# The last graph layer's 512-feature pass: two of four heads' scores moved from VectorE to TensorE and ScalarE

## What was changed

Heads 2 and 3 of the 512-feature pass leave VectorE. For each of them TensorE takes the gathered rows as stationary operand and the identity as moving one, so that G and T come out transposed and added in PSUM: one product of T with the identity repeated for the two slots (256 columns), and one of G for each slot (128 columns). ScalarE copies the 512 columns out of PSUM through its Relu, TensorE multiplies each of the four 128x128 blocks by a column of `att`, and VectorE copies the four results to the scores of the other heads. VectorE's three operations now take the first two heads, 128x512 elements, and ScalarE negates half of T. As the positive part of G + T comes whole on this way, the target's linear column of these heads is scaled by the slope. The ring of `larger` becomes one buffer, with a drain before it is written, in the 256-feature pass too. The order of work on TensorE becomes: columns, flips, sums.

```diff
@@ -809,13 +809,14 @@
     f, W, NP_ = F // H, F + H, len(run_rows)
     att_row, att_cols, by_pe = att
     HD, HP = H - by_pe, H // NP_
-    CH, RING, MR, WR, SR = 3, 12, 6, 6, 4
+    CH, RING, WR, SR = 3, 12, 6, 4
     chunks = [(s, min(CH, R - s)) for s in range(0, R, CH)]
     with phase(nc) as ph:
         G = ph.sb("G", [P, RING, K, W])
         T = ph.sb("T", [P, RING, W])
-        larger = ph.sb("larger", [P, MR, K, F])
-        turned = ph.sb("turned", [P, 2, K, max(by_pe, 1), P])
+        larger = ph.sb("larger", [P, K, HD * f])
+        turned = ph.sb("turned", [P, 2, max(by_pe, 1), K, P])
+        ident_k = ph.sb("ident_k", [P, K, P])
         weighed = ph.sb("weighed", [P, WR, K, W])
         state = ph.sb("state", [P, SR, W])
         bent = ph.sb("bent", [P, 2, CH, K, H])
@@ -830,6 +831,7 @@
         psum_m = ph.ps("psum_m", [P, 512])
         psum_e = ph.ps("psum_e", [P, 512])
         gathered, stored = ph.sem_ring("gathered", RING), ph.sem_ring("stored", SR)
+        have_ident = ph.sem("have_ident")
         t_ready, maxed, flipped, flat_ready, attended, taken, scored, powered, weighed_made, summed, state_made = (
             ph.sem(n) for n in ("t_ready", "maxed", "flipped", "flat_ready", "attended", "taken", "scored", "powered",
                                 "weighed_made", "summed", "state_made"))
@@ -855,16 +857,16 @@
                     act.wait_ge(gathered[r % RING], 16 * (K + 1) * (r // RING + 1))
                     if r >= 2:
                         act.wait_ge(maxed, r - 1)
-                    act.activation(minus_t[:, r % 2, 0:F].rearrange("p (h f) -> p h f", h=H),
-                                   T[:, r % RING, :].rearrange("p (h g) -> p h g", h=H)[:, :, 0:f], ACT.Copy,
+                    act.activation(minus_t[:, r % 2, 0:HD * f].rearrange("p (h f) -> p h f", h=HD),
+                                   T[:, r % RING, :].rearrange("p (h g) -> p h g", h=H)[:, 0:HD, 0:f], ACT.Copy,
                                    scale=-1.0).then_inc(t_ready, 1)
 
                 def flatten(r):
                     act.wait_ge(flipped, r + 1)
                     if r >= 2:
                         act.wait_ge(attended, r - 1)
-                    act.activation(turned[:, r % 2].rearrange("p k h e -> p (k h e)"), psum_m[:, 0:K * by_pe * P],
-                                   ACT.Copy).then_inc(flat_ready, 1)
+                    act.activation(turned[:, r % 2].rearrange("p h k e -> p (h k e)"), psum_m[:, 0:K * by_pe * P],
+                                   ACT.Relu).then_inc(flat_ready, 1)
 
                 def power(c, s, n):
                     act.wait_ge(scored, c + 1)
@@ -886,10 +888,10 @@
                 negate(0)
                 negate(1)
                 for r in range(R + 5):
+                    if by_pe and r < R:
+                        flatten(r)
                     if r + 2 < R:
                         negate(r + 2)
-                    if by_pe and r < R:
-                        flatten(r)
                     c = (r - 5) // CH
                     if r >= 5 and (r - 5) % CH == 0:
                         power(c, *chunks[c])
@@ -899,14 +901,16 @@
             @block.tensor
             def _(pe):
                 def flip(r):
-                    pe.wait_ge(maxed, r + 1)
+                    pe.wait_ge(gathered[r % RING], 16 * (K + 1) * (r // RING + 1))
                     if r:
                         pe.wait_ge(flat_ready, r)
-                    for k in range(K):
-                        for h in range(by_pe):
-                            at = (k * by_pe + h) * P
-                            last = pe.transpose(psum_m[:, at:at + P], larger[:, r % MR, k, (HD + h) * f:(HD + h + 1) * f],
-                                                C.ident[:])
+                    for h in range(by_pe):
+                        at, of = h * K * P, (HD + h) * (f + 1)
+                        pe.matmul(psum_m[:, at:at + K * P], T[:, r % RING, of:of + f],
+                                  ident_k[:].rearrange("p k n -> p (k n)"), start=True, stop=False)
+                        for k in range(K):
+                            last = pe.matmul(psum_m[:, at + k * P:at + (k + 1) * P], G[:, r % RING, k, of:of + f],
+                                             C.ident[:], start=False, stop=(k == K - 1))
                     last.then_inc(flipped, 1)
 
                 def attend(r):
@@ -916,7 +920,7 @@
                     for k in range(K):
                         for h in range(by_pe):
                             at = k * by_pe + h
-                            last = pe.matmul(psum_e[:, at:at + 1], turned[:, r % 2, k, h, :],
+                            last = pe.matmul(psum_e[:, at:at + 1], turned[:, r % 2, h, k, :],
                                              att_cols[:, HD + h:HD + h + 1], start=True, stop=True)
                     last.then_inc(attended, 1)
 
@@ -932,29 +936,32 @@
                                              start=(k == 0), stop=(k == K - 1))
                     last.then_inc(summed, 1)
 
+                if by_pe:
+                    pe.wait_ge(have_ident, 1)
                 for r in range(R + 6):
+                    if by_pe and 1 <= r <= R:
+                        attend(r - 1)
+                    if by_pe and r < R:
+                        flip(r)
                     if r >= 6:
                         add_slots(r - 6)
-                    if by_pe and r < R:
-                        flip(r)
-                    if by_pe and 1 <= r <= R:
-                        attend(r - 1)
 
             @block.vector
             def _(v):
                 v.tensor_scalar(lowered[:], e.mask[:], 1.0, MASKED, ALU.subtract, ALU.mult)
                 v.memset(top[:, 0, :], -MASKED / 10)
+                if by_pe:
+                    v.tensor_copy(ident_k[:], wide(C.ident[:], 1, K)).then_inc(have_ident, 1)
 
                 def compare(r):
+                    mine = larger[:]
                     v.wait_ge(t_ready, r + 1)
-                    if by_pe and r >= MR:
-                        v.wait_ge(flipped, r - MR + 1)
-                    v.tensor_tensor(larger[:, r % MR].rearrange("p k (h f) -> p k h f", h=H),
-                                    G[:, r % RING].rearrange("p k (h g) -> p k h g", h=H)[:, :, :, 0:f],
-                                    wide(minus_t[:, r % 2, 0:F].rearrange("p (h f) -> p h f", h=H), 1, K),
+                    v.drain()
+                    v.tensor_tensor(mine.rearrange("p k (h f) -> p k h f", h=HD),
+                                    G[:, r % RING].rearrange("p k (h g) -> p k h g", h=H)[:, :, 0:HD, 0:f],
+                                    wide(minus_t[:, r % 2, 0:HD * f].rearrange("p (h f) -> p h f", h=HD), 1, K),
                                     ALU.max).then_inc(maxed, 1)
                     v.drain()
-                    mine = larger[:, r % MR, :, 0:HD * f]
                     v.tensor_tensor(mine, mine, wide(att_row[:, 0:HD * f], 1, K), ALU.mult)
                     v.drain()
                     v.tensor_reduce(bent[:, r // CH % 2, r % CH, :, 0:HD], mine.rearrange("p k (h f) -> p k h f", h=HD),
@@ -1011,8 +1018,8 @@
                 for r in range(R + 7):
                     if r < R:
                         compare(r)
-                    if by_pe and 1 <= r <= R:
-                        take(r - 1)
+                    if by_pe and 2 <= r <= R + 1:
+                        take(r - 2)
                     if r >= 7:
                         v.drain()
                         carry_on(r - 7)
@@ -2406,13 +2413,13 @@
                          (cols1[:], a["L3_gnn_a1_cols"])])
             with turned() as xT:
                 project(nc, C, xT, [(a[f"L3_gnn_{name}"][:, k * D:(k + 1) * D], None,
-                                     linear_part(att1[:, k * D:(k + 1) * D], 2, slope if side == 0 else 1.0),
+                                     linear_part(att1[:, k * D:(k + 1) * D], 2, slope if side == 0 or k else 1.0),
                                      [(pairs[side][:, k * (D + 2):(k + 1) * (D + 2)], 0, D + 2)])
                                     for side, name in enumerate(("W1l", "W1r")) for k in range(2)], D, extra=2, heads=2)
             both = Pass(main, pairs[0], pairs[1], 2 * D, 2 * D + 4, 4, slope, "att", "b", main.is_any)
             both.parts = [Pass(main, None, None, D, D + 2, 2, slope, "att", "b", main.is_any) for k in range(2)]
             edge_pass(nc, C, both, [ToTable(hidden[:, k * D:(k + 1) * D], D, bias=bias1[:, k * D:(k + 1) * D])
-                                    for k in range(2)], att=(att1, cols1, 0))
+                                    for k in range(2)], att=(att1, cols1, 2))
             with turned(cols=2 * D, table=hidden, norm=False) as xT:
                 project(nc, C, xT, [(a[f"L3_gnn_{name}"], None, linear_part(att2[:], 1, slope if side == 0 else 1.0),
                                      [(singles[side], 0, D + 1)])
```

## The program it belongs to

```python
def gatv2_conv(x, src, dst, Wl, Wr, att, bias, heads, ch, concat):
    n = x.shape[0]
    xl = (x @ Wl).reshape(n, heads, ch)
    xr = (x @ Wr).reshape(n, heads, ch)
    g = xl[src] + xr[dst]
    e = jnp.einsum('ehc,hc->eh', jax.nn.leaky_relu(g, NEG), att)      # NEG = 0.2
    e_max = jax.ops.segment_max(e, dst, num_segments=n)
    p = jnp.exp(e - e_max[dst])
    denom = jax.ops.segment_sum(p, dst, num_segments=n)
    alpha = p / denom[dst]
    out = jax.ops.segment_sum(alpha[:, :, None] * xl[src], dst, num_segments=n)
    out = out.reshape(n, heads * ch) if concat else out.mean(axis=1)
    return out + bias
...
h = jax.nn.relu(gatv2_conv(x, src, dst, W1l, W1r, a1, b1, HEADS, HID, True))   # 4 heads of 128
return gatv2_conv(h, src, dst, W2l, W2r, a2, b2, 1, OUT, False)                # 1 head of 256
```

## Baseline

| what | value |
| --- | --- |
| time, median of three runs (lowest to highest) | 10035.18 us (10021.96 to 10039.56) |
| time of the profiled execution | 10036.3 us |
| span of the profiled execution | 10034.5 us |
| mean granted TensorE clock | 0.713 of full speed |
| busy in the span: TensorE, VectorE, ScalarE, GpSimd | 55%, 55%, 30%, 50% |
| in 7400 to 7800 us, inside the 512-feature pass: the same four | 51%, 89%, 51%, 50% |

### Profiler output for the unedited kernel

The page is one execution under the profiler, slowest core; times in us unless marked ns, Lnnn a source line. Parts: engine busy times, 40 slices in busy tenths (PEclk is TensorE's granted clock), DMA queues, the critical chain, the costliest instruction groups (busy, mean ns, idle before and its releaser), DMA issues. The chain is left out here.

```text
span 10034.5 us, 99416 instructions
## 1 busy us (share of the span) xinstructions
PE 5473.5 (55%) x20113; PEld 4056.9 (40%) x20113; DVE 5555.2 (55%) x14651; ACT 2989.6 (30%) x8992; POOL 4984.9 (50%) x5076
## 2 busy tenths in 40 slices
PE   1333664745527766766763234774555546555496
PEld 1332433634426434444432233773333334223385
DVE  8664664558763112122127444468888875777432
ACT  1002871110013332333320046324555522333121
POOL 0775762157501774774764757105444433777301
PEclk9998776867758667667665555897777767555698
DMA  1322652545401553554541111016666643554254
GB/s 60 51 48 64 160 153 91 176 117 158 124 16 44 157 158 116 158 151 122 158 144 40 35 12 13 21 45 182 177 176 176 178 120 114 136 135 131 91 180 148
DMA packets 754668, 1137.96 MB, mean 113 GB/s; under 512 B 179239, under 2 KB 569050, under 8 KB 753850
## 3 DMA queue, kind: packets, MB, share of 16 engines
q0 software_dynamic: 245568, 612.79, 23.2%
q1 hardware_dynamic: 508666, 520.67, 16.3%
HBM read 798.04 MB, written 334.92 MB: 113 GB/s over the span
## 5 line engine op out<-in xcount | busy, mean ns | idle before, releaser
L930 PE MATMUL psum_s<-weighed,ident 128*128 128x258 f32 (+1 forms) x2652 | 1122.2, 585 | 1115.7 <-DVE state L1005 626.2
L598 POOL DMA_INDIRECT G<-l_mixed,src_main x1326 | 1255.9, 947 | 844.5 <-POOLq L68 441.3
L621 PE MATMUL psum<-weighed,ident 128*128 128x256 f32 x2652 | 1175.3, 590 | 530.1 <-ACT weighed L610 527.4
L930 PEld LDWEIGHTS psum_s<-weighed,ident 128*128 128x128 f32 x2652 | 716.5, 288 | 1521.0 <-ACT weighed L882 1374.1
L716 PE MATMUL psum<-weighed,ident 128*128 128x260 f32 (+2 forms) x2380 | 854.2, 517 | 767.4 <-DVE state L781 343.9
L621 PEld LDWEIGHTS psum<-weighed,ident 128*128 128x128 f32 x2652 | 672.6, 280 | 1031.5 <-ACT weighed L610 937.9
L634 DVE SCALAR_TENSOR_TENSOR state<-state,cont_main,psum 128x256 f32<-128x256 f32 x660 | 317.2, 481 | 1334.9 <-PE psum L621 1334.9
L716 PEld LDWEIGHTS psum<-weighed,ident 128*128 128x128 f32 x2380 | 610.5, 291 | 1010.7 <-issue 389.7
L847 POOL DMA_INDIRECT G<-l_left,src_main x884 | 883.3, 999 | 269.4 <-issue 269.4
L684 POOL DMA_INDIRECT G<-l_source,src_main x884 | 839.2, 949 | 281.8 <-issue 238.6
L610 ACT ACTIVATE weighed<-G,weight_main 128x256 f32<-128x256 f32 x1326 | 601.0, 500 | 1103.5 <-DMA G<-l_mixed,src_main 1103.5
(11 more groups left out here) (413 smaller groups left out, 10689.4 us busy)
## 6 DMA issues: line engine op xcount, KB each, us to landing
run<-state SPq DMA_DIRECT2D x663, 128.0 KB, 1.9
run<-state SPq DMA_DIRECT2D x442, 129.0 KB, 3.2
w1s<-in_L_ffn_w SPq DMA_DIRECT2D x32, 1024.0 KB
w2s<-in_L_ffn_w SPq DMA_DIRECT2D x32, 1024.0 KB, 6.1
run<-state SPq DMA_DIRECT2D x221, 132.0 KB, 2.0
run<-state SPq DMA_DIRECT2D x221, 130.0 KB, 3.3
run<-state SPq DMA_DIRECT2D x221, 128.5 KB, 2.1
rows_i<-in_dst_rows SPq DMA_DIRECT2D x56, 448.0 KB, 4.7
```

The source lines that it names most:

```text
L598: pool.indirect_dma_start(out=G[:, r % RING, k, :], out_offset=None, in_=e.source, in_offset=bass.IndirectOffsetOnAxis(ap=g.src[:, r * K + ...
L621: last = pe.matmul(psum[:, r % WR, 0:F], C.ident[:], weighed[:, r % WR, k, :], start=(k == 0), stop=(k == K - 1))
L930: last = pe.matmul(psum_s[:, r % 2, part, 0:w], C.ident[:], weighed[:, r % WR, k, part * w:(part + 1) * w], start=(k == 0), stop=(k == K - 1))
```

## Expected

The prediction took TensorE to become the limit of the 512-feature pass: 4.4 to 5.2 us a row, 5.4 with waits, so 0.54 us saved on 221 rows, about 120 us, giving 9915 us, range 9800 to 10080 us.

## Timing with the edit

The kernel needs nearly the same time, 0.45% less.

The changed kernel takes 9992.51 us (median), the kernel before, measured beside it, 10038.24 us: a ratio of 0.9955, 95% interval 0.9942 to 0.9968. One of six executions of the changed kernel, 10371.6 us at a granted clock of 0.65, was in a slower state and is left out of the ratio. The kernel is faster by about 46 us, where about 120 were forecast.

What follows compares the result with a forecast made beforehand.

Steps and rivals of the forecast that it cites:

- VectorE paced the 512-feature pass before: 512-feature pass before the change: VectorE busy 357 of 400 us, a row 5.94 us; halving three operations saves some 1.8 us.
- VectorE at 4.4 us a row: VectorE in the changed 512-feature pass: three halved operations, plus a small copy and a drain, about 4.4 us a row.
- TensorE at 4.4 to 5.2 us a row at full clock: TensorE in the 512-feature pass: sums 1.7, T products 0.8, G 1.0, columns 0.9 to 1.7 us a row.
- The eight small column products: TensorE in the 512-feature pass: eight one-column instructions a row with fresh weights, 0.9 to 1.7 us in all.
- With waits between engines I take 5.4 us a row: 512-feature pass: row time with waits included, 0.54 us saved on each of 221 rows, about 120 us.
- Its clock should rise most of the way: TensorE, as busiest engine in the 512-feature pass: granted clock rises from 0.72 most of the way to 1.00.
- The danger named for the other side: Waits among TensorE, ScalarE and VectorE keep the clock near 0.72: row 7.3 us, about 10340 us; chance of slower 0.22.
- worth little: 256-feature pass: it gains a drain, said to be worth little; no size given.

Runs made afterwards that it cites:

- run 154: No run number: 154 counts comparisons in the changed kernel without the work on heads 2 and 3 on TensorE and ScalarE; 9748.66 us, ratio 0.9714.

## Review

### Why the prediction was right in direction and wrong in size

The main cause of the small gain: on every third row TensorE waits for VectorE, and then runs at half clock for some 3 us; that wait and its clock cost 222 us, nearly five times what the change gained. In the changed kernel VectorE does, after a row's running sums, the exponents of three rows, then the next comparison, and only then copies the column products (those with a column of `att`) out of PSUM, in 0.15 us. TensorE may not make the next column products before that, stands idle for 2.0 us, and its granted clock then falls to 0.50. Undisturbed rows take TensorE 4.39 us, the disturbed one 8.29. With the copy moved ahead of the comparison, and nothing else, the kernel took 9770.5 us instead of 9992.5, at a granted clock of 1.00 from 6850 to 7800 us. With the copy left where it is and needless products in the waiting time it took 9882.7 us: so 110 us are the clock's fall and about as much is the wait.

Point by point:

- VectorE paced the 512-feature pass before, with three operations of 1.22 us a row that halve: right in the main. They became 0.69 us each, and with the work on heads 2 and 3 left out on TensorE and ScalarE the kernel took 9748.7 us, 288 less than before.
- VectorE at 4.4 us a row: nearly right. In that same run 154 comparisons fell into 700 us, 4.55 us a row.
- TensorE at 4.4 to 5.2 us a row at full clock, for sums, flips (the transposing products) and column products: right, at the lower edge; 4.39 us measured on rows without a wait. The eight small column products, priced at 0.9 to 1.7 us, took 0.95.
- "With waits between engines I take 5.4 us a row": this is the step that failed. The wait was put in as one allowance on top of TensorE's work at full clock, without following VectorE's order of work. Over the 4.39 us measured the allowance comes to 1.0 us a row; the wait and the lower clock behind it took 3.90 us on every third row, 1.30 us a row, and rows took 5.69 us. By the traces this pass gained 63.4 us where about 120 were forecast, and the 256-feature pass lost 19.7, which leaves 43.7, near the 46 measured.
- "Its clock should rise most of the way": it rose from 0.72 to 0.90 on the average of the pass, but that average is full clock on two rows and half for some 3 us of the third, behind the wait. The danger named for the other side, waits that break up TensorE's work and hold the clock down, was the right mechanism, and its clock cost 110 us; it did not make the kernel slower, since it struck only one row in three (8.29, 4.39 and 4.39 us, 5.69 on the average, where a row took 5.94).
- The drain in the 256-feature pass "worth little": wrong. Before, a comparison started while the row's last running sum was still finishing, at 8807.26 us beside a sum that ran to 8807.34; with the drain and one buffer it started 0.09 us after the sum's end. Over 221 rows the pass grew from 841.3 to 861.0 us. With the six buffers back and the drain gone in this pass alone it took 841.5 us, and the kernel 9977.0, about 15 us less. Four runs with the drain and one buffer spread from 853.0 to 862.8 us, so the two together cost this pass 11 to 22 us; which of them does was not measured.

With the copy moved ahead a row still takes 4.62 us on the average of three, not 4.39: on the third row TensorE waits 0.45 us for the same copy, which stands behind the exponents.

### What to carry to other kernels

When work moves to another engine, follow the hand-over in both engines' program order: a copy of 0.15 us that frees a single PSUM buffer held the next engine back by 2 us because it stood behind unrelated work, and moving it ahead was worth 222 us, nearly five times the change itself. Price a TensorE wait as long as this one twice, once for the wait and once for the lower clock behind it. A second place in PSUM for the column products might also have let TensorE go on; no run tried it. Look also at what a shared helper changes in passes that do not use the new path.

### What the runs showed of the hardware

A TensorE wait of 2.00 us was followed by a granted clock of 0.83 over the 1.14 us of work behind it and of 0.53 over the next 3.24 us, while waits of up to 0.9 us (27.4 us in 50 waits from 7000 to 7700 us, in the kernel with the copy ahead) left it at 1.00. Keeping TensorE busy in that wait with products that nobody uses kept the clock at 1.00 (7000 to 7800 us) and made the kernel 110 us faster. The page "TensorE: Matmul & The Clock Gate" of the Trainium skill, section "HAM oscillation — how this bites in real kernels", advises for its loop to do all products of a block before the engine waits, so that its clock stays up. Here the order was mended in VectorE's program and not in TensorE's, and the clock stayed at 1.00 there too, with 222 us gained.
